# The end of the last graph layer: own projections of chunk 11 among the last products, normalised rows through another PSUM bank

### What does this kernel compute?

```python
for i in range(L):                      # L = 3
    agg = segment_sum(h[src], dst) / deg
    z = agg @ Wl[i] + b[i] + h @ Wr[i]
    z = (z - rmean[i]) * rsqrt(rvar[i] + EPS) * gamma[i] + beta[i]
    if i != L - 1:
        z = relu(z)
    h = z + h
x = x + h + mix(xn)
xn = layernorm(x)
gate_logits = xn @ gate_w + gate_b      # 16 experts, the best 2 of each row
x = x + ffn(xn)                         # only the chosen experts' rows are computed
```

### What was edited?

In the last layer alone, the pass over chunk 12 is written out in a function of its own (`routed_end`). The four projections of chunk 11 stand behind batches 2, 5, 8 and 11; the flips and gates of its normalised rows stand behind the last batch, and use `bank[1]` in place of `flips`. The rank products of chunk 10 move from behind batch 2 to behind batch 9. VectorE normalises tile i-1 after it has finished tile i. GpSimd sends one tile of chunk 10 between two `rstd`. The load of the remainder's mixed rows waits for the first tile of chunk 11 in place of all four. Two memsets move ahead of the remainder's projection.

```diff
+        normal_flips = lambda n: bank[1] if n in (CHUNKS - 1, CHUNKS) else flips
...
-                    if routed and not (n == 0 and i == 0):
+                    if routed and not (n == 0 and i == 0) and not (n == CHUNKS - 1 and i > 0) and n != CHUNKS:
                         pe.wait_ge(xnT_ready, chunk_count(n, 4, i))
...
+                    if routed:
+                        routed_end(ty)
+                        return
                     chunk(CHUNKS, CHUNKS - 1, ty)
...
+                def routed_end(ty):
+                    n, before = CHUNKS, CHUNKS - 1
+                    for a in range(HALVES):
+                        pe.wait_ge(agg_out[a], n)
+                    for b in range(BATCHES):
+                        pe.wait_ge(landed[b % SLOTS], 16 * (BATCHES // SLOTS) * n + 16 * (b // SLOTS + 1))
+                        products(n, b, ty)
+                        if b == 0:
+                            flip(before, 0)
+                            gate(before, -1)
+                        if b % 3 == 2 and b < 12:
+                            project(before, b // 3)
+                        if b % 3 == 0 and 0 < b < 12:
+                            flip(before, b // 3)
+                        if b == 9:
+                            rank(before - 1, 4)
+                    pe.wait_ge(ranks_read, before)
+                    for i in range(3):
+                        flip_normal(before, i)
+                        gate(before, i)
+                    pe.wait_ge(rows_out, 1)
+                    for a in range(HALVES):
+                        nc.tensor.transpose(sums_of[1][a][:, 0:P], last_rows[:, a * P:(a + 1) * P], mem.ident).then_inc(last_flipped, 1)
+                    flip(n, 0)
+                    flip_normal(before, 3)
+                    gate(before, 3)
+                    project(n, 0)
+                    flip_normal(n, 0)
+                    gate(n, 0)
+                    rank(before, 5)
...
                 def mixed_rows(n):
-                    if n != 0:
+                    if n == CHUNKS:
+                        act.wait_ge(added, 4 * (CHUNKS - 1) + 1)
+                    elif n != 0:
                         act.wait_ge(added, chunk_count(n, 4, 0))
...
-                        if routed:
+                        if routed and n != CHUNKS - 1:
                             take_normal(n, i)
...
                 if routed:
+                    chunk(CHUNKS - 2)
+                    chunk(CHUNKS - 1)
                     mixed_rows(CHUNKS)
+                    for i in range(3):
+                        take_normal(CHUNKS - 1, i)
                 copy_rows(CHUNKS, 0)
+                if routed:
+                    act.wait_ge(z_ps, 4 * (CHUNKS - 1) + 3 + CREDIT)
                 take(CHUNKS, 0)
...
                 if routed:
+                    take_normal(CHUNKS - 1, 3)
                     take_normal(CHUNKS, 0)
...
+                    chunk(CHUNKS - 2)
+                    for i in range(4):
+                        rstd(CHUNKS - 1, i)
+                        send(CHUNKS - 2, range(i, i + 1))
                     rstd(CHUNKS, 0)
...
-                chunk(CHUNKS - 1, CHUNKS)
+                if routed:
+                    sums(CHUNKS - 1)
+                    route(CHUNKS - 2, 4)
+                    for i in range(4):
+                        finish(CHUNKS - 1, i)
+                        add_mixed(CHUNKS - 1, i)
+                        if i == 0:
+                            places(CHUNKS - 2, 4)
+                        else:
+                            normalise(CHUNKS - 1, i - 1)
+                else:
+                    chunk(CHUNKS - 1, CHUNKS)
                 dve.wait_ge(batch_done, BATCHES * (CHUNKS + 1))
                 nc.vector.tensor_copy(last_rows, bank[0][:, 0:D]).then_inc(rows_out, 1)
+                if routed:
+                    normalise(CHUNKS - 1, 3)
+                    step(nc.vector.memset(keep[:], 1.0))
+                    step(nc.vector.memset(parts(keep, 5)[:, :, 0:1], 0.0))
```

More of the change, by code:

```diff
@@ L1167, in flip_normal @@
                     for a in range(HALVES):
-                        last = nc.tensor.transpose(flips[:, a * P:(a + 1) * P], xn[:, xn_slot(n, i), a * P:(a + 1) * P], mem.ident)
+                        last = nc.tensor.transpose(normal_flips(n)[:, a * P:(a + 1) * P], xn[:, xn_slot(n, i), a * P:(a + 1) * P], mem.ident)
                     last.then_inc(xn_flipped, 1)
@@ L1232, in everything @@
                         between(CHUNKS, 0, k, False)
-                    if routed:
[L1234 to L1239, removed]
+                def routed_end(ty):
[28 more added lines that the diff above has]
+                    rank(before, 5)
+                    pe.wait_ge(tables_ready, 1)
+                    for k in range(3):
+                        nc.tensor.matmul(flips[0:1, k * P:(k + 1) * P], tile_cols[:, k:k + 1], mem.ident, start=True, stop=True)
+                    nc.tensor.matmul(flips[:, 3 * P:4 * P], xnT[:, 0:P], mem.ident, start=True, stop=True).then_inc(tables_ps, 1)
@@ L1261, in take_normal @@
                     act.wait_ge(xn_flipped, chunk_count(n, 4, i + 1))
-                    nc.scalar.copy(xnT[:], flips[:, 0:D]).then_inc(xnT_ready, 1)
+                    nc.scalar.copy(xnT[:], normal_flips(n)[:, 0:D]).then_inc(xnT_ready, 1)
                 def mixed_rows(n):
-                    if n != 0:
+                    if n == CHUNKS:
+                        act.wait_ge(added, 4 * (CHUNKS - 1) + 1)
+                    elif n != 0:
                         act.wait_ge(added, chunk_count(n, 4, 0))
@@ L1288, in _ @@
                 chunk(1)
-                with act.Fori(0, CHUNKS // 2 - 1) as m:
+                with act.Fori(0, CHUNKS // 2 - (2 if routed else 1)) as m:
                     chunk((m, 2))
@@ L1314, in send @@
                         pool.sem_inc(send_turn, 1)
-                        for i in range(tiles):
+                        for i in (range(tiles) if isinstance(tiles, int) else tiles):
                             r, slot = (TAIL, 0) if i == 4 else (P, 4 * half + i)
@@ L1333, in _ @@
                     chunk(1)
-                    with pool.Fori(0, CHUNKS // 2 - 1) as m:
+                    with pool.Fori(0, CHUNKS // 2 - 2) as m:
                         chunk((m, 2))
                         chunk((m, 3))
+                    chunk(CHUNKS - 2)
+                    for i in range(4):
+                        rstd(CHUNKS - 1, i)
+                        send(CHUNKS - 2, range(i, i + 1))
                     rstd(CHUNKS, 0)
@@ L1571, in _ @@
                     normalise(CHUNKS, 0)
-                    step(nc.vector.memset(keep[:], 1.0))
-                    step(nc.vector.memset(parts(keep, 5)[:, :, 0:1], 0.0))
                     route(CHUNKS - 1, 5)
```

### Where does the old version spend its time?

How to read it: one execution, slowest core, us unless ns; L and a number is a source line. 1 busy time by engine, 2 the same in 40 slices (tenths; PEclk the granted TensorE clock), 3 DMA queues, 4 the chain that set the end, 5 groups by cost and what they waited for, 6 DMA issues and landing times. The chain is left out here.

```text
span 4208.2 us, 67541 instructions
## 1 busy us (share of the span) xinstructions
PE 3424.2 (81%) x14979; PEld 2537.9 (60%) x14980; DVE 2484.4 (59%) x6458; ACT 1072.9 (25%) x2364; POOL 483.4 (11%) x512
## 2 busy tenths in 40 slices
PE   1878627776666689999989999999999993899950
PEld 0555414444333268888878888878888883566630
DVE  7997779999987587777751111132333333455547
ACT  0431103478999900000000000000000000222223
POOL 1530010000000000000000000001111112442225
PEclk6996559999999799999999999999999996999975
DMA  3000001245555477777767777767777776333334
GB/s 92 1 1 30 31 20 74 108 184 224 239 243 242 181 241 242 245 240 242 240 215 246 245 244 244 245 218 262 259 259 262 257 251 215 108 96 97 95 95 140
DMA packets 225860, 754.76 MB, mean 179 GB/s; under 512 B 27616, under 2 KB 104055, under 8 KB 224207
## 3 DMA queue, kind: packets, MB, share of 16 engines
q1 hardware_dynamic: 177492, 558.61, 40.9%
q10 hardware_dynamic: 36396, 163.77, 9.6%
q0 software_dynamic: 11856, 31.03, 2.0%
HBM read 552.44 MB, written 200.85 MB: 179 GB/s over the span
## 5 line engine op out<-in xcount | busy, mean ns | idle before, releaser
L1133 PE MATMUL psum<-counts_slot,h_hi 128*128 128x512 f32 x3456 | 1112.8, 403 | 36.2 <-DMA counts_slot<-counts 36.2
L1133 PE MATMUL psum<-counts_slot,h_lo 128*128 128x512 f32 x3456 | 1071.1, 391 | 0.0
L943 PE MATMUL psum<-hot_col,hot_lane 128*128 128x512 bf16 x2208 | 585.4, 402 | 248.8 <-DVE hot_col L918 155.2
L1133 PEld LDWEIGHTS psum<-counts_slot,h_lo 128*128 128x128 f32 x3456 | 650.9, 188 | 139.9
L1133 PEld LDWEIGHTS psum<-counts_slot,h_hi 128*128 128x128 f32 x3456 | 637.3, 189 | 159.5 <-issue 38.5
L943 PEld LDWEIGHTS psum<-hot_col,hot_lane 128*128 128x128 bf16 x2208 | 308.1, 145 | 526.3 <-issue 455.2
L918 DVE TENSOR_SCALAR hot_col<-iota_h,step_cols 128x512 bf16<-128x512 f16 x2208 | 607.6, 363 | 0.0
L1407 DVE TENSOR_TENSOR z<-psum,bn_rows 128x256 f32<-128x256 f32 x147 | 62.4, 425 | 835.2 <-PE psum L1161 833.9
L1392 DVE TENSOR_TENSOR bn_rows<-bn_rows,counts_slot 128x512 f32<-128x512 f32 (+1 forms) x612 | 404.2, 660 | 50.6 <-DVE bn_rows L1392 36.4
L968 ACT COPY bucket_tiles<-psum 128x512 f32<-128x512 f32 (+1 forms) x637 | 360.4, 566 | 194.0 <-POOLq L954 174.3
L971 ACT COPY psum<-zeros 128x512 f32<-128x512 f32 x636 | 382.7, 602 | 0.1
(11 more groups left out here) (322 smaller groups left out, 3700.7 us busy)
## 6 DMA issues: line engine op xcount, KB each, us to landing
counts_slot<-counts SPq DMA_DIRECT2D x576, 768.0 KB, 4.1
counts<-bucket_tiles ACTq DMA_DIRECT2D x180, 768.0 KB, 3.3
w<-in_L_ffn_w SPq DMA_DIRECT2D x32, 512.0 KB, 8.7
slot_x<-slot_rows SPq DMA_DIRECT2D x113, 129.0 KB, 2.3
row_plus_b<-in_L_ffn_b SPq DMA_DIRECT2D x113, 128.0 KB, 3.0
counts<-bucket_tiles ACTq DMA_DIRECT2D x12, 1024.0 KB, 3.9
token_rows<-token_out SPq DMA_DIRECT2D x48, 256.0 KB, 2.7
counts_slot_last<-counts SPq DMA_DIRECT2D x36, 256.0 KB, 2.7
```

Of the source, the lines that this page charges most:

```text
L943: nc.tensor.matmul(mem.psum[:, bass.ds(bank, CHUNK)], hot_lane[:, j, :, i], hot_col[:, j, i, :], start=False, stop=False, skip_group_check ...
L1133: last = nc.tensor.matmul(sums_of[parity(n)][a][:, :], form(rows[:, s, a * P:(a + 1) * P]), form(cells), start=start, stop=stop)
```

### What were the times without the change?

| | us |
|---|---|
| median of 3 runs (lowest, highest) | 4202.85 (4201.68, 4204.21) |
| the profiled execution's own time | 4209.95 |
| its span | 4208.2 |
| TensorE busy (share of the span) | 3424.2 (81%) |
| VectorE busy | 2484.4 (59%) |
| ScalarE busy | 1072.9 (25%) |
| GpSimd busy | 483.4 (11%) |
| granted TensorE clock, mean | 0.919 of full speed |

### Faster or slower?

New time over old: 0.9952, so close to no change.

| | before | after |
|---|---|---|
| median, us (5 runs each, lowest to highest) | 4202.85 (4198.1 to 4204.21) | 4181.54 (4181.2 to 4184.09) |
| span of the profiled execution, us | 4208.2 | 4179.7 |

The medians are 21.3 us apart. The ratio of the mean times is 0.9952, with a 95% interval of 0.9938 to 0.9965. The profiled spans differ by 28.5 us, but the first product of chunk 12 starts at 3474.45 in the one trace and at 3467.57 in the other: 6.9 us of that lie ahead of chunk 12. The profiled execution of the kernel before, 4209.95 us, was itself 7.1 us above the median. The yardstick is a duration inside one trace: from the first product of chunk 12 to the first of the last sends.

The account below looks back on a forecast made before the run. No throughput bound, but one chain of short steps with engines waiting in a ring: remainder's first add 15 us earlier, plus the 3.26 us mixed-row wait gone, sum 18 us off, 4185 us; 4178 to 4194 with 8 chances in 10.

Parts of the forecast that it names:

- The change cuts the ring: Chunk 12's pass: projections no longer wait for normalised rows, so TensorE reaches batch 9 at about 3489 us.
- The late rank products leave VectorE idle: VectorE in chunk 12's pass: done with tile 0 at 3484.5, idle until the rank products at 3489; 4.7 us.
- What is left is VectorE's order: VectorE's tile 0, idle stretch, 3.2 us of places, then three tiles at 3.0 plus 0.45 each last until about 3502.6.
- The wait for mixed rows goes: At the remainder: the 3.26 us wait for mixed rows disappears, since their load now starts long before.
- The rest moves as a block: Routing, ten sends and expert stage stay unchanged; the first of the last sends moves from 3546.6 to about 3528.
- The way to the other side: Idle time (4.7 us), three serial flip-copy-gate rounds (7.4) and six sends (7.6) eat the 18 us: about 4204 us.

### Why was the prediction right, and the term that was wrong?

The forecast was 4185 us, 18 us off; measured were 4181.54 us, 21.3 off. The main cause of the gain is the order of TensorE's work in the pass over chunk 12. Before, each projection of chunk 11 but the first stood behind the flip of the normalised rows of the tile before it, and those rows needed VectorE and GpSimd, which in turn needed the projection. With this ring cut by the new order, and the sends, the load of the remainder's mixed rows and the memsets left as they were, the stretch from chunk 12's first product to the first of the last sends fell from 72.2 to 57.7 us and the time to 4187.84 us against 4204.13. The new sends, load and memsets in the old order gave 64.8 us and 4197.64 us; all together give 52.4 us. Undoing the second PSUM bank, or VectorE's stagger (it normalises a tile after it has finished the next), cost nothing: 52.0 and 51.9 us. The two were not undone together, so that the 14.5 us are the order's alone is concluded by exclusion.

- "The change cuts the ring": right. The pass over chunk 12's products took 23.6 us in place of 43.2. The rank products of chunk 10, by which VectorE works out the rows' places, came 14.9 us after chunk 12's first product, where 14.5 had been worked out. The two terms named for those 14.5, ten batches of 0.72 us and three projections of 1.5, make only 11.7; the flips of chunk 11's own rows and one gate, which fill most of the rest, were not listed.
- "The late rank products leave VectorE idle": right in size, 5.4 us where 4.7 had been expected. The steps behind it were a little shorter than forecast: working out the rows' places took 2.3 us, not 3.2, and a tile with its normalising 3.25, not 3.45. So the remainder's first add came 16.5 us earlier, counted from chunk 12's first product, not 15.
- "What is left is VectorE's order": this step was wrong, though it moved the sum by little. It took VectorE's idle time as part of the chain. With the rank products moved forward from behind the tenth batch to behind the fifth, the 5.4 us of idle time vanished, and the stretch from chunk 12's first product to the first of the last sends was 52.6 us, not shorter than 52.4. TensorE stood for its last counts (1.26 and 0.53 us) and did the rounds of flip, copy and gate at a granted clock of 0.50 instead of 0.79. Two engines were about equally late there, and the forecast's sum had priced only one of them.
- "The wait for mixed rows goes": right in size, 3.26 us before and none after. But the cause was given too narrowly as the early issue of the load of the remainder's mixed rows. With the load issued late again in the new order it still cost no wait: VectorE came to it 9.5 us after its issue, when it had landed. In the kernel before, VectorE came to it 7.7 us after its issue (3520.87 and 3528.6), soon enough to stand.
- "The rest moves as a block": right. From the first of the last sends to the expert stage's first instruction it is 30.0 us before and 29.9 after, and from there to the end 631.5 and 629.9. The 21.3 us in the medians and the 19.8 us inside the traces (72.2 to 52.4) agree within the interval of the ratio (about 15 to 26 us).
- The way to the other side, in which idle time, serial rounds and sends eat the gain, gave back 3.0 us and not 18: the stretch behind the last product, up to the remainder's first add, grew from 9.6 to 12.6 us. The three serial rounds of flip, copy and gate in it took 5.8 us, not 7.4. The sends between the powers that GpSimd takes made no wait: VectorE's normalising of chunk 11 shows no idle time ahead of it. With the sends put back into one block, VectorE waited 5.35 us for the power behind them.

TensorE's clock is part of the gain. The pass over chunk 12 had a granted clock of 0.80 before, with waits of 3.21, 6.43 and 2.87 us in it, and 1.00 after. TensorE's idle time in the pass fell from 14.5 to 2.7 us and its busy time from 28.7 to 20.9. Of these 7.8 us, the three flips and three gates that went behind the products had taken 4.4; what is left, about 3.4 us, is an estimate of what the clock gave. The Trainium skill, in "TensorE: Matmul & The Clock Gate", section "HAM oscillation — how this bites in real kernels", tells of a loop in which each group of matmuls waits for the next load and so starts at the low clock every time. The traces agree, though the wait here is for VectorE: a pair of flips took 0.69 us behind the wait of 6.43, and 0.38 where nothing had paused.

That a PSUM bank of their own for the normalised rows did nothing (52.0 us with one bank, 52.4 with two) was not foreseen as such: the forecast put no price on it. The Trainium skill, in "Perfetto Trace Analysis", section "Matmuls", advises to rotate independent matmul groups through PSUM banks, so that the evacuation of one overlaps the next. In this order it has nothing to overlap with but one copy: with one bank, TensorE waited 0.52 us at that place.

### What carries over to other kernels?

Where two engines wait for each other tile by tile, look first for a piece of work in the fixed order of one of them that the next tile does not need, and move it behind. Here that gave 14.5 of 19.8 us, while a second bank and a stagger, made for the same end, each gave nothing that could be measured. Removing an engine's idle time gains only up to the point where the next engine is the late one: ask how late that engine is before pricing it, and at which clock it would do its part.

### What was not expected of the hardware?

Work that came earlier met a lower clock on TensorE. When VectorE's normalised rows of tile 2 came 5.5 us sooner (21.5 us after chunk 12's first product in place of 27.0, with the rank products moved ahead), the 19 matmuls that follow the last product took 4.52 us in place of 3.32, at a granted clock of 0.50 in place of 0.79, after two waits for counts in the batches ahead. With VectorE's stagger undone, the products took longer (25.0 us in place of 23.6, at 0.93 in place of 1.00), but the three rounds of flip, copy and gate behind them ran at 1.00 and took 4.1 us in place of 5.8. From chunk 12's first product to the remainder's first add it was then 35.7 us, the shortest of all (36.2 in the changed kernel). With one bank and the stagger kept it went the same way (24.9 and 4.0 us, 35.9 in all), so the stagger is not the reason; what set the clock there is not shown, with one trace of each kernel.
